# 48 first-stage and 20 second-stage expert tiles inside the state-space stage, with the spread of C and the sums between the two pieces of a tile

## What was changed

48 of the 72 first-layer tiles stand in the state-space stage (24 ahead of it), and so do 20 of the second layer (52 behind it). Eight of the 48 stand beside the preparation of batch 0, in 16 steps without states. The second-layer tiles begin six steps after the last of the first layer, in batch 5; they need a table of their own, made from the counts after batch 3 and rounded down to full tiles, and in the end another table for the rest. On TensorE the piece of a tile is now split: `expert_first`, then the spread of C and the sum of a state, then `expert_second`. GpSimd works out the shares of a tile's rows three tiles ahead instead of one. VectorE places a routed batch after the batch's states instead of ahead of its sum.

```diff
-DONE_AT = (2, 3, 4, 5, 6, 7)
-EARLY = 32
+DONE_AT = (1, 2, 3, 4, 5, 6, 7)
+FULL_AT = (3, B - 1)
+EARLY = 24
+AHEAD_OF_TWO = 20
+PAUSE = 6
+INSIDE = LATE + AHEAD_OF_TWO
...
-            for b in range(2):
-                for n in sorted(norm):
-                    norm[n](b, b)
-                if b == 0:
-                    for n in sorted(prepare):
-                        prepare[n](0, 0)
+            for n in sorted(norm):
+                norm[n](0, 0)
+            states(-1, 1, True, True)
             start()
...
+        def tile_step(b, n):
+            return NS * (b + 1) + n
+        def begins(i):
+            return 2 * i + (PAUSE if i >= LATE else 0)
+        def source(i):
+            return ffn1 if i < LATE else ffn2
+        def tile_at(g, k):
+            return tile_that_begins[g - k] if g - k in tile_that_begins else None
...
             def add_rows(i):
                 n = i % NY
-                if i + 1 < LATE:
-                    known(i + 1)
                 if i:
                     pool.wait_ge(t_stored, 16 * i)
                     pool.wait_ge(t_ticked, i)
+                if i + NY - 1 < LATE or LATE <= i < INSIDE - NY + 1:
+                    known(i + NY - 1)
...
+                    if b == FULL_AT[0] + 2:
+                        if n == 1:
+                            dve.wait_ge(t_known, LATE)
+                            way2.find_tiles(dve, 1)
+                        if n == 3:
+                            way2.read_tables(dve, tile_u)
...
-                        if n == 15:
-                            way2.place(dve, b - 1, 1 - par)
-                            way2.weigh(dve, b - 1, 1 - par)
...
+                if b >= 1:
+                    way2.place(dve, b - 1, 1 - par)
+                    way2.weigh(dve, b - 1, 1 - par)
...
+            def expert_first(g):
+                for k, step in ((2, turn_hidden), (1, raise_)):
+                    if tile_at(g, k) is not None:
+                        step(tile_at(g, k))
+            def expert_second(g):
+                for k, step in ((0, gate), (3, lower), (-1, turn_x)):
+                    if tile_at(g, k) is not None:
+                        step(tile_at(g, k))
...
+            def in_front():
+                turn_x(0)
+                for n in range(NS):
+                    between(n, -1, 1, True, True, {}, prepare)
+                    expert_first(n)
+                    expert_second(n)
...
                     if n < NS - 2:
                         spread_b(b, par, n + 2)
                     elif nxt:
                         spread_b(b + 1, 1 - par, 0)
-                    expert_step(NS * b + n)
+                    if n:
+                        expert_first(tile_step(b, n))
+                    spread_c(b, par, n + 1)
+                    add_up(b, par, n)
+                    expert_second(tile_step(b, n))
                     between(n, b, par, nxt, more, {}, prepare)
...
-                    spread_c(b, par, n + 1)
-                    add_up(b, par, n)
...
-            build_ffn(nc, sems, "f2", cf, ffn_in, xs2, out_rows, way2, pool_dmas[1][1])
+            build_ffn(nc, sems, "f2", cf, ffn_in, xs2, out_rows, way2, pool_dmas[1][1], first=AHEAD_OF_TWO, n_tiles=MTILES - AHEAD_OF_TWO)
```

More of the change, by code:

```diff
@@ L188, in build_attention @@
         NW = 5
-        way.begin(sems, ctx, x, B, [misc[1], misc[0]], misc[0], attnT, by_level=True)
+        way.begin(sems, ctx, x, B, [misc[1], misc[0]], misc[0], attnT, level_at=DONE_AT)
         def schedule(eng, norm, project, values, maxima, attend):
@@ L548, in _ @@
             way.weigh(dve, B - 1, (B - 1) % 2)
-            way.finish_dve_by_level(dve)
+            way.find_pads(dve)
+            way.find_tiles(dve, len(DONE_AT))
+            way.read_tables(dve, misc[0])
         @block.tensor
@@ L737, in _ @@
             way.count(pe, B - 1)
-            way.widen_tables(pe)
+            way.widen_tables(pe, misc[0], 1)
     return used + way.used
@@ L813, in begin @@
         self.turn_banks, self.logit_bank = turn_banks, logit_bank
-        self.x, self.depth, self.by_level = x, depth, by_level
+        self.x, self.depth, self.level_at, self.full_first = x, depth, level_at, full_first
+        self.plans, self.ends_done = 0, 1
+        NL = len(level_at)
         self.stats_ = sb("stats", [P, QT, 6])
@@ L866, in begin @@
         self.tables_wide = sem("tables_wide")
+        self.tables_ready = sem("tables_ready")
     def start_dve(self, dve):
@@ L950, in place @@
                                      self.free[:, :].rearrange("p (e a) -> p e a", a=1).to_broadcast([P, E, QT]), ALU.add))
-        if self.by_level and r in DONE_AT:
-            nc.vector.tensor_copy(self.levels[:, DONE_AT.index(r), :], self.run[:, :, QT - 1]).then_inc(self.level_kept, 1)
+        if r in self.level_at:
+            nc.vector.tensor_copy(self.levels[:, self.level_at.index(r), :], self.run[:, :, QT - 1]).then_inc(self.level_kept, 1)
         then(nc.vector.tensor_copy(self.free[:, :], self.run[:, :, QT - 1]))
@@ L989, in weigh @@
         nc.vector.tensor_tensor(row_w, row_w, self.tmp[:, :, :], ALU.add).then_inc(self.row_ready, 1)
-    def finish_dve(self, dve):
-        nc = self.nc
-        done = 1
-        def then(ins):
[L996 to L1028, removed]
@@ L1031, in finish_dve_by_level, with _then_end, find_pads @@
-    def finish_dve_by_level(self, dve):
-        nc = self.nc
[L1036 to L1042, removed]
+    def _then_end(self, dve, ins):
+        self.ends_done += 1
+        ins.then_inc(self.step_end, 1)
+        dve.wait_ge(self.step_end, self.ends_done)
+    def find_pads(self, dve):
+        nc = self.nc
+        self._then_end(dve, nc.vector.tensor_tensor(self.padf[:, :], self.free[:, :], self.part.to_broadcast([P, E]), ALU.add))
+        nc.vector.tensor_copy(self.pads[:, :], self.padf[:, :]).then_inc(self.pads_ready, 1)
@@ L1044, in over_levels, with find_tiles @@
+    def find_tiles(self, dve, NL):
+        nc = self.nc
+        CELLS = NL * E
+        def then(ins):
+            self._then_end(dve, ins)
         def over_levels(a):
@@ L1050, in flat @@
             return a.rearrange("p l e -> p (l e)")
-        count, ends, starts, off, open_, own = (self.cell[name] for name in ("count", "ends", "starts", "off", "open", "own"))
+        count, ends, starts, off, open_, own = (self.cell[name][:, 0:NL, :]
+                                                for name in ("count", "ends", "starts", "off", "open", "own"))
         dve.wait_ge(self.level_kept, NL)
-        then(nc.vector.tensor_tensor(self.padf[:, :], self.free[:, :], self.part.to_broadcast([P, E]), ALU.add))
-        nc.vector.tensor_copy(self.pads[:, :], self.padf[:, :]).then_inc(self.pads_ready, 1)
-        upto, before = self.tiles_to[:, 1:, :], self.tiles_to[:, 0:NL, :]
+        upto, before = self.tiles_to[:, 1:1 + NL, :], self.tiles_to[:, 0:NL, :]
         nc.vector.memset(self.tiles_to[:, 0, :], 0.0)
-        then(nc.vector.tensor_tensor(upto, self.levels[:, :, :], over_levels(self.region), ALU.subtract))
-        then(nc.vector.tensor_scalar(upto, upto, 1.0 / P, (P - 1) / (2.0 * P), ALU.mult, ALU.add))
+        then(nc.vector.tensor_tensor(upto, self.levels[:, 0:NL, :], over_levels(self.region), ALU.subtract))
+        half = (P - 1) / (2.0 * P)
+        if self.full_first:
+            then(nc.vector.tensor_scalar(self.tiles_to[:, 1, :], self.tiles_to[:, 1, :], 1.0 / P, -half, ALU.mult, ALU.add))
+            if NL > 1:
+                then(nc.vector.tensor_scalar(self.tiles_to[:, 2:1 + NL, :], self.tiles_to[:, 2:1 + NL, :], 1.0 / P, half, ALU.mult, ALU.add))
+        else:
+            then(nc.vector.tensor_scalar(upto, upto, 1.0 / P, half, ALU.mult, ALU.add))
         then(nc.vector.tensor_scalar(upto, upto, MAGIC, MAGIC, ALU.add, ALU.subtract))
@@ L1085, in finish_dve_by_level, with read_tables, then @@
                                 ALU.mult).then_inc(self.cells_ready, 1)
-        dve.wait_ge(self.tables_wide, 1)
-        wide = self.logit_bank[:, 288:288 + 2 * MTILES].rearrange("p (k t) -> p k t", k=2)
+    def read_tables(self, dve, bank):
+        nc = self.nc
+        def then(ins):
+            self._then_end(dve, ins)
+        self.plans += 1
+        dve.wait_ge(self.tables_wide, self.plans)
+        wide = bank[:, 288:288 + 2 * MTILES].rearrange("p (k t) -> p k t", k=2)
         then(nc.vector.tensor_scalar(self.tile_expert[:, :], wide[:, 0, :], float(E), None, ALU.add))
@@ L1090, in finish_dve_by_level, with widen_tables @@
         then(nc.vector.tensor_scalar(self.tile_row[:, :], wide[:, 1, :], float(P), None, ALU.mult))
[L1091 to L1098, removed]
+        nc.vector.tensor_tensor(self.is_expert[:, :, :], self.iota[:, 0:1, :].to_broadcast([P, MTILES, E]),
+                                self.tile_expert_f[:, :].rearrange("p (t a) -> p t a", a=1).to_broadcast([P, MTILES, E]),
+                                ALU.is_equal).then_inc(self.tables_ready, 1)
```

(185 more changed lines are left out.)

29 lines of the change are left out of this document (15 added, 14 removed).

## What the kernel has to compute

```python
x = x + attention(layernorm(x))     # 16 heads, causal
x = x + ffn(layernorm(x))           # top 2 of 8 experts, F = 512
x = x + mamba(layernorm(x))         # conv of 4 taps, 16 states, scan over 512 tokens
x = x + ffn(layernorm(x))

def ffn(x):
    top_vals, top_idx = top_k(x @ router_w, 2)
    combine = scatter(softmax(top_vals), top_idx)              # [T, 8]
    hidden = silu(x @ w1[e]) * (x @ w3[e])                     # for each expert e
    return sum over e of combine[:, e] * (hidden @ w2[e])

def mamba(x):
    xc = silu(conv(x));  dt = softplus(xc @ x_proj_dt_w.T @ dt_proj_w.T + dt_proj_b)
    h = exp(dt * A) * h + dt * B_ssm * xc                      # 16 states a channel
    y = sum over n of h[n] * C_ssm[n]
    return y + D_param * xc
```

## Where the time went without the edit

| what | us |
|---|---|
| median of 3 runs (lowest, highest) | 2459.47 (2457.06, 2461.67) |
| time of the profiled execution | 2464.34 |
| its span | 2462.5 |
| first scan of the state-space stage begins | 1100.6 |
| `yT` of batch 0, of batch 7 begin | 1203.8, 1977.4 |
| first transfer of rows in the second expert stage | 2021.23 |
| busy over the span: TensorE, VectorE, ScalarE, GpSimd | 1969.0, 1302.0, 957.8, 729.3 |
| mean granted clock of TensorE | 0.903 of full |

### One profiled run, no edit

How to read it: one execution, slowest core, us unless ns; L and a number is a source line. 1 busy time by engine, 2 the same in 40 slices (tenths; PEclk the granted TensorE clock), 3 DMA queues, 4 the chain that set the end, 5 groups by cost and what they waited for, 6 DMA issues and landing times. The chain is left out here.

```text
span 2462.5 us, 28771 instructions
## 1 busy us (share of the span) xinstructions
PE 1969.0 (80%) x8482; PEld 1089.6 (44%) x8483; DVE 1302.0 (53%) x2436; ACT 957.8 (39%) x1743; POOL 729.3 (30%) x837
## 2 busy tenths in 40 slices
PE   2787887887888399839896969697777629999998
PEld 1344444444444256514443434353333215666665
DVE  4545555555552222227885767777899932222222
ACT  1143433433434122246674737465544212222222
POOL 0001011011011234322453444534335033444443
PEclk9698998998999699969997989898888859999999
DMA  4704224224220462224544535252000036222221
GB/s 141 148 1 105 52 53 105 53 52 104 52 54 27 147 174 45 39 77 135 150 118 127 146 100 167 84 167 79 15 27 24 2 113 200 43 48 45 44 44 27
DMA packets 140827, 205.42 MB, mean 83 GB/s; under 512 B 16528, under 2 KB 101328, under 8 KB 137552
## 3 DMA queue, kind: packets, MB, share of 16 engines
q1 hardware_dynamic: 108848, 155.79, 22.8%
q0 software_dynamic: 31872, 48.30, 9.8%
HBM read 144.17 MB, written 61.55 MB: 84 GB/s over the span
## 5 line engine op out<-in xcount | busy, mean ns | idle before, releaser
L1949 DVE TENSOR_TENSOR_SCAN ma_hs<-ma_dA,ma_dBx 128x1024 f32<-128x1024 f32 x128 | 310.9, 2429 | 0.0
L458 DVE TENSOR_REDUCE rowmax<-mx 128x1 f32<-128x384 f32 (+3 forms) x352 | 211.7, 638 | 155.9 <-PE mx L605 152.7
L1324 DVE TENSOR_TENSOR f_hid<-f_gate,f_up_p 128x512 f32<-128x512 f32 x104 | 71.6, 688 | 402.0 <-PE f_up_p L1374 402.0
L386 ACT ACTIVATE probs<-sc 128x384 f32<-128x384 f32 (+1 forms) x384 | 184.0, 528 | 247.6 <-PE sc L636 245.8
L2095 PE MATMUL ma_yp<-ma_hC,cf 128*128 128x512 f32 x512 | 262.2, 637 | 0.6 <-DVE ma_hC L1959 0.6
L1959 DVE TENSOR_TENSOR ma_hC<-ma_hs,ma_bC 128x1024 f32<-128x1024 f32 x128 | 155.8, 1218 | 131.2 <-issue 129.6
L603 PE MATMUL mx<-KS,QS 96*128 96x384 bf16 (+3 forms) x512 | 147.6, 336 | 69.7 <-DVE rowmax L458 62.7
L1369 PE MATMUL f_gate_p<-f_w,f_exT 128*128 x416 | 199.9, 604 | 2.0 <-ACT f_exT L1288 1.3
L1392 PE MATMUL f_out_p<-f_w,f_hT 128*128 x832 | 197.1, 380 | 2.0 <-ACT f_hT L1296 1.5
L1374 PE MATMUL f_up_p<-f_w,f_exT 128*128 x416 | 197.5, 597 | 0.0
L1872 ACT ACTIVATE ma_dA<-ma_dt,ma_A 128x511 f32<-128x511 f32 x256 | 169.0, 713 | 28.6 <-DVE ma_hs L1949 22.5
(11 more groups left out here) (276 smaller groups left out, 3443.1 us busy)
## 6 DMA issues: line engine op xcount, KB each, us to landing
ma_tw<-in_w_dram SPq DMA_DIRECT2D x120, 512.0 KB, 3.9
f_w<-in_w_dram SPq DMA_DIRECT2D x48, 512.0 KB, 4.5
f_xin<-expert_rows_f POOLq DMA_DIRECT2D x104, 132.5 KB, 2.4
qk_parts<-parts SPq DMA_DIRECT2D x8, 1536.0 KB, 6.1
QS<-qk_parts SPq DMA_DIRECT2D x16, 384.0 KB, 8.4
KS<-qk_parts SPq DMA_DIRECT2D x16, 384.0 KB, 10.2
ma_txin<-expert_rows_f SPq DMA_DIRECT2D x40, 132.5 KB, 3.7
QS<-qk_parts SPq DMA_DIRECT2D x16, 256.0 KB, 10.7
```

The lines of the kernel that those rows point to most:

```text
L386: nc.scalar.activation(probs[h % 4][:, c0:c1], sc[n][:, 0:c1 - c0], ACT.Exp, scale=HD ** -0.5).then_inc(exp_done, 1)
L458: nc.vector.tensor_reduce(rowmax[:, i, h:h + n], mx[u % 2][:, 0:n * (i + 1) * P].rearrange("p (h k) -> p h k", h=n), AX.X, ALU.max).then_i ...
L1949: nc.vector.tensor_tensor_scan(hs[n % 2][:, :, :].rearrange(flat), dA[n % AHEAD][:, :, :].rearrange(flat), dBx[n % 2][:, :, :].rearrange(f ...
```

## A guess before measuring

TensorE was taken to bound both expert stages, with the state-space bound changing with the tiles. Terms -47 + 35 - 50 + 60 + 12 - 86 = -76, rounded to -70, gave 2390 us, range 2335 to 2445.

## On the chip

Run time went down by 1.1%.

| | before | after |
|---|---|---|
| median, us (lowest, highest; runs) | 2460.57 (2457.06, 2466.47; 4) | 2434.62 (2433.46, 2437.80; 4) |
| ratio to before (95% interval) | 1 | 0.9894 (0.9872 to 0.9916) |
| span of the profiled execution, us | 2462.5 | 2432.7 |
| busy, us: TensorE, VectorE, ScalarE, GpSimd | 1969.0, 1302.0, 957.8, 729.3 | 1956.1, 1281.7, 1026.9, 737.6 |

A forecast was written before the change was run, and what follows sets the result against it.

The forecast's parts named there:

- their tables: State-space stage and end: the two tables of tiles and the longer tail were to add 12 us.
- The spread of C behind both pieces of a tile: State-space batches with tiles: a state's spread of C waits behind both pieces, said to explain 127 us against TensorE's 104.
- 6.33 and 6.39 us: State-space stage: when a piece waits 6.39 us for ScalarE, VectorE's hC was said to wait 6.33 us with it.
- Batches 1 to 4 were to save 50 us: State-space stage: new order and earlier shares were to shorten four batches with tiles, 50 us off in all.
- The forecast's 114 us: State-space stage: forecast time of a batch with tiles under the change, instead of 127 us.
- The last three batches were to cost 60 us more: End of state-space stage: 20 second-stage tiles were to make each batch some 107 us instead of 87, 60 us added.
- The 58 us of TensorE's work without tiles: Last three batches: TensorE's base of 58 us, plus 6.7 tiles of 5.82 us, was to give 97 us.
- The second expert stage was to save 86 us: Last stage: losing 20 tiles was to save 116 us, less 30 given back for weights loading in expert order.
- The wait for the sixth expert's weights: Start of second expert stage: first tile belongs to expert 5 or so, weights load in order; 30 us given back.
- Tiles beside the preparation of batch 0 were to cost 35 us against 47 saved: Eight tiles leave the first expert stage, 47 us off; beside batch 0's preparation they make about 50 us 85, 35 back.
- The strongest way to be slower: Whole kernel: late tiles cost 40 us per batch and the new order gives nothing, 2493 us; chance of slower 0.09.

## Afterwards

### Why the prediction had the direction right and the size wrong

The forecast was 2390 us, 70 off; the measured median is 2434.62, 26 off, just inside the range of 2335 to 2445.

The main cause of the measured gain is a small piece of work on GpSimd that the forecast named only in passing, without a price of its own. The shares by which a tile's rows are scaled are now worked out three tiles ahead. Alone on the kernel before, that gives 39.5 us (2459.8 to 2420.4 us). Before, a share stood in GpSimd's program behind the scatter of a routed batch; ScalarE waited for it up to 23.3 us, and TensorE, in need of the same bank, 9.6 to 9.9, once in each of batches 2 to 5. With the shares moved alone these four waits are gone, and TensorE's waits for ScalarE's copy of rows fall from 67.0 to 27.7 us. Taken out of the changed kernel, the early shares cost 135 us (2434.6 to 2569.8 us): there VectorE places the routed batch later, so the scatter and a share behind it come later too, and TensorE waits up to 22.6 us at a time. The rest of the change, together, gives back 14 us of the 39.5. That the time fell, and into the range, was luck as far as the new order goes, to which the forecast gave most of the gain of batches 1 to 4.

The terms of the forecast add up to -76 us, the traces to -29.8. Of these 46 us, 19 lie in batches 1 to 4, 20 in the second-layer tiles with their tables and the last stage, and 7 in the tiles beside the preparation and batch 0.

Point by point:

- *The spread of C behind both pieces of a tile was said to be the cause of the gap between 104 us of TensorE's work and 127 us of a batch, and the new order its cure.* This is the step that failed in its mechanism. The new order alone on the kernel before made it 8.7 us slower (2468.9 us); taken back out of the changed kernel it made that 20.5 us faster (2414.1 us). VectorE's wait moved from the product by C (21.9 us in batch 3 with the old order, 3.9 with the new) to the tile's hidden product (3.5 and 21.2 us). TensorE, the busiest engine in these batches, had as much to do and was held by ScalarE's copy as before. The forecast read a wait of VectorE as the bound beside a wait of TensorE of nearly the same length, 6.33 and 6.39 us; the second had its cause two engines further on.
- *The wait shown for it was the wrong instance.* The 6.39 us wait of TensorE in batch 3 has no GpSimd behind it: just ahead of that copy ScalarE waited 7.6 us for VectorE's choice of experts. It is still there with the shares ahead (the longest is 6.4 us), in each of batches 1 to 4; no run took it away. Of the 16.5 us that TensorE waited for ScalarE's copies in that batch, what went is the one wait of 9.7.
- *Batches 1 to 4 were to save 50 us.* They saved 30.9. With the shares alone they saved 33.7, and batches 2 to 4 take 119.4 us each; with all of the change but the new order they saved 41.8 and took 117 us each on average. So the shares give most of the gain, the order takes some 11 us back, and some 8 come from parts not run alone (the later placing, ScalarE's order, the tiles moved ahead). The forecast's 114 us was reached by none of these on average.
- *The last three batches were to cost 60 us more.* They cost 86; this is the step that failed in its size. One part is a wait that the change makes and that the sum left out: the share of the first second-layer tile stood behind the next batch's softplus, and TensorE idled 14.2 us; with it moved ahead the kernel took 2420.2 us, 14.4 less. The other part is the base of the sum. The 58 us of TensorE's work without tiles were read from a window that is nearly batch 7 alone, which prepares no next batch. By the trace before, batch 7 itself had 53.5 us, batch 6 had 63.4 and batch 5, with the end of the last first-layer tiles, 68.1, 61.7 on average. A batch with eight tiles then comes to 104.6 us of TensorE's work and 119.5 of time, about as in batches 2 to 4.
- *The second expert stage was to save 86 us.* The traces show 79.9 from the end of batch 7 on. The wait for the sixth expert's weights was put at 30 us and is 35.2, and the stretch from the end of batch 7 to the stage's first matmul grew by some 2 us (50.6 to 52.9). This term stood.
- *Tiles beside the preparation of batch 0 were to cost 35 us against 47 saved.* They cost 42.5 against 49.0, by the traces; no run isolates this.

Seen as a whole, the move of second-layer tiles was worth next to nothing as it was made: with the 20 tiles left in their own stage the kernel took 2430.5 us, 4.1 less. Without the 14.4 us wait for the first share it gains, 2420.2 us against 2430.5. The strongest way to be slower was that the new order gives nothing and that late tiles cost 40 us a batch, 100 in all. On the order it was nearer than the forecast, and the late tiles' 86 us lie between its 100 and the forecast's 60; the early shares hid it. Why the new order costs 20 us, rather than nothing, is open. In the traces 15.6 us of it are spread over the eight batches. In batch 3 TensorE is busy 104.57 and 104.55 us, and the 2 us there are not in one wait; in batch 4, with the largest part (4.7 us), it is busy 105.1 us with the new order and 102.3 without, at a mean granted clock of 0.92 and 0.94.

### What to carry to other kernels

Follow a wait back until an engine was busy or free to choose: a tensor engine waiting for a copy, which waits for a tiny operand, which stands in program order behind a scatter, is mended where the operand is made. Before work is moved into the idle time of another stage, add up what the target engine already does there, in the very batches that receive it; moved tiles that cost 4.3 us in the new place (86 us for 20) and leave a 35 us wait in the old one are an even trade against 5.82 us each. Look there for the first tile's operands too: with one of them made earlier, 14.4 of the 86 us were gone and the trade paid. When a change has several parts, run each alone: here one part, the early shares, was 14 us better than the whole, and the new order of pieces was a loss.

### What the runs showed of the hardware

After the idle stretch at the start of batch 3 TensorE runs at half clock for some microseconds. The windows of the changed kernel there (stretch, length, busy us of TensorE, its weight loads, VectorE, ScalarE and GpSimd, granted clock, DMA share, GB/s):

```profile
1436.68:1446.23 9.55, 1.71 (x14) 1.30 (x13) 9.04 (x25) 1.87 (x2) 0.53 (x2) 0.83 0.22 71
1446.23:1451.00 4.77, 4.24 (x6) 1.81 (x7) 4.77 (x4) 0.00 (x0) 3.86 (x4) 0.50 0.19 68
1451.00:1455.00 4.00, 4.00 (x11) 1.96 (x10) 2.98 (x2) 0.85 (x2) 3.46 (x2) 0.72 0.17 58
1455.00:1480.00 25.00, 24.78 (x82) 13.40 (x81) 19.04 (x24) 16.67 (x32) 12.59 (x25) 1.00 0.72 191
```

TensorE is busy 1.71 us of the first 9.55, then granted 0.50, the lower of its two levels (1.2 GHz), and from 1455 us on 1.00 (2.4 GHz). The four matmuls of `add_up` took 3.62 us in the second stretch and 1.88 later in the same batch. So the first sum after the pause costs 1.7 us more than a later one in this batch. The Trainium skill, "TensorE: Matmul & The Clock Gate", Part 1, names the same two levels; the trace agrees, 0.50 and 1.00.
